# Paired C products on GpSimd and a third B product there, in a selective state-space scan

## The edit

C products are made for two states in one instruction of 128x1024, at the odd steps, once the scan of the second state is done. States 8, 12 and 15 (before: 10 and 15) have their B product on GpSimd, at steps 0, 2 and 10 (before: 2 and 10), written in place into the row buffer `cc` instead of into a buffer of its own. ScalarE writes the decay of these states one step earlier. TensorE adds state n four steps after its step instead of three. The DMA spreads three B rows for each tile instead of two (the row count follows NB).

```diff
-LAG = 3
+LAG = 4
...
-POOL_B = (10, 15)
-AT_STEP = {2: 0, 10: 1}
+POOL_B = (8, 12, 15)
+AT_STEP = {0: 0, 2: 1, 10: 2}
...
-TURN = [n if n in POOL_B else n - LEAD + 0.5 for n in range(S)]
+TURN = [n - 1 if n in POOL_B else n - LEAD + 0.5 for n in range(S)]
...
-        dbp = sb("dbp", [P, NB, TB])
...
-                if not first:
-                    sp.wait_ge(dbp_done, (tau - 1) * NB)
                 sp.dma_start(cc[par][:, S:S + NB, :].rearrange("p n t -> p (n t)"),
...
                 pool.wait_ge(b_in[par], count * 16)
-                if not first:
-                    pool.wait_ge(scan_done, (g - 1) * S + POOL_B[k] + 1)
-                pool.tensor_tensor(dbp[:, k, :], cc[par][:, S + k, :], du[par][:, :], ALU.mult).then_inc(dbp_done, 1)
+                pool.wait_ge(du_done, g + 1)
+                pool.tensor_tensor(cc[par][:, S + k, :], cc[par][:, S + k, :], du[par][:, :],
+                                   ALU.mult).then_inc(dbp_done, 1)
...
-                if n % 4 == 0:
+                if n % 2 == 0:
+                    return
+                if n % 4 == 1:
                     pool.wait_ge(c_in[par][n // 4], count * 16)
                 pool.wait_ge(scan_done, c + 1)
                 if not first or n >= 8:
                     pool.wait_ge(sum_mm, c - 7)
-                pool.tensor_tensor(pr[:, n % 8, :], h[:, n, :], cc[par][:, n, :], ALU.mult).then_inc(prod_done, 1)
+                pair = slice((n - 1) % 8, (n - 1) % 8 + 2)
+                pool.tensor_tensor(pr[:, pair, :], h[:, n - 1:n + 1, :], cc[par][:, n - 1:n + 1, :], ALU.mult)\
+                    .then_inc(prod_done, 2)
...
-                    decay, inp = bbank[n % 4][:, :], dbp[:, POOL_B.index(n), :]
+                    decay, inp = bbank[n % 4][:, :], cc[par][:, S + POOL_B.index(n), :]
...
             def step(n, g, par, first):
-                if n in POOL_B:
-                    decay(n, g, par, first)
+                if n + 1 in POOL_B:
+                    decay(n + 1, g, par, first)
```

More of the change, by code:

```diff
@@ L1087, in _ @@
                         for n in range(K, S):
-                            step(n, g, s, None, False)
+                            step(n, g, s, b * PAIRS + i + 1, False)
                         for n in range(K):
```

## What the kernel has to compute

```python
delta = jax.nn.softplus(dt @ dt_proj_w.T + dt_proj_b)
A = -jnp.exp(A_log)

def step(h, t):
    d, b, c, xt = t
    h = h * jnp.exp(d[:, None] * A) + (d * xt)[:, None] * b[None, :]
    return (h, h @ c)
...
y = ys + xc * D
y = y * jax.nn.silu(z)
```

## Where the time went without the edit

| what | value |
|---|---|
| median of 3 runs | 11340.07 us (11336.38 to 11342.09) |
| profiled execution: time / span | 11337.67 us / 11335.8 us |
| granted TensorE clock, mean | 0.997 |
| TensorE / VectorE / ScalarE / GpSimd busy, whole span | 93% / 84% / 68% / 71% |
| the same in 8000 to 8530 us (state space) | 489.99 / 526.05 / 439.12 / 492.02 us of 530.00 |
| DMA share in that stretch | 0.46, at 178 GB/s |
| scans on VectorE, mean | 1264 ns, x3596 and 1272 ns, x513 |
| B products on VectorE, mean | 674 ns, x3597 |
| C products on GpSimd, mean | 1269 ns, x4109 |
| DMA of one tile's C rows, 4 parts, issue to landing | 8.1 us; of its B rows, issued behind them, 11.4 us |

### Profiler output for the unedited kernel

How to read it: one execution, slowest core, us unless ns; L and a number is a source line. 1 busy time by engine, 2 the same in 40 slices (tenths; PEclk the granted TensorE clock), 3 DMA queues, 4 the chain that set the end, 5 groups by cost and what they waited for, 6 DMA issues and landing times.

```text
span 11335.8 us, 162757 instructions
## 1 busy us (share of the span) xinstructions
PE 10489.1 (93%) x35816; PEld 3856.6 (34%) x35816; DVE 9567.2 (84%) x12496; ACT 7754.1 (68%) x12782; POOL 8090.8 (71%) x6558
## 2 busy tenths in 40 slices
PE   4999999999999899999999999999999999999998
PEld 1333333333333333333333333333333333333333
DVE  4555655555654699999999999999999999999999
ACT  2444344344443688888888888888888888888888
POOL 7242241340400599999999999999999999999999
PEclk9999999999999999999999999999999999999999
DMA  2011010010100344444444444444444444444444
GB/s 63 10 26 33 3 33 17 20 33 11 25 3 4 119 185 182 171 185 183 171 183 183 171 183 184 172 181 185 172 180 185 173 179 185 174 178 185 176 176 186
DMA packets 408765, 1435.32 MB, mean 127 GB/s; under 512 B 180386, under 2 KB 180514, under 8 KB 268198
## 3 DMA queue, kind: packets, MB, share of 16 engines
q1 hardware_dynamic: 408486, 1431.85, 33.7%
HBM read 1380.04 MB, written 51.62 MB: 126 GB/s over the span
## 4 chain that ended last, share of the span: by engine, by line
DVE 25%; issue 24%; PE 8%; ACT 5%; POOL 3%; DVEq 2%; POOLq 0%; ACTq 0%; DMA 0%; SPq 0%
DVE bbank L1145 11%; DVE h L1166 10%; POOL e L1042 3%; PE vbank L1349 2%; PE vbank L1348 2%; PE ybank L1400 2%; DVE qn L1135 2%; ACT L1223 1%; ACT sz L1220 1%; PE ubank L1352 1%; PE bbank L1390 1%; ACT da L1290 1%; ACT so L1258 1%; DVE dl L1124 1%; DVE yb L1131 1%
## 5 line engine op out<-in xcount | busy, mean ns | idle before, releaser
L1076 POOL TENSOR_TENSOR pr<-h,cc 128x512 f32<-128x512 f32 x4109 | 5153.2, 1269 | 542.9 <-DVE h L1166 542.9
L1166 DVE TENSOR_TENSOR_SCAN h<-da,h,bbank 128x512 f32<-128x512 f32 x3596 | 4504.8, 1264 | 0.0
L1400 PE MATMUL ybank<-pr,m_small 128*128 128x512 f32 x8212 | 4141.7, 595 | 0.7 <-POOL pr L1076 0.7
L1290 ACT ACTIVATE da<-dl,a 128x512 f32<-128x512 f32 x3599 | 2445.6, 713 | 148.8 <-DVE dl L1124 138.9
L339 DVE TENSOR_REDUCE mpart<-s 128x1 f32<-128x512 f32 x2048 | 1345.3, 686 | 1363.8 <-PE s L635 1357.7
L1145 DVE TENSOR_TENSOR bbank<-bbank,du 128x512 f32<-128x512 f32 x3597 | 2424.2, 674 | 4.3 <-POOL du L1046 2.5
L585 ACT ACTIVATE prob<-st 128x512 f32<-128x512 f32 x2048 | 1102.4, 595 | 1884.3 <-PE st L767 1850.8
L1390 PE MATMUL bbank<-bcs,selb 96*128 96x512 bf16 x3598 | 1387.3, 386 | 474.1 <-DVE h L1166 457.9
L1400 PEld LDWEIGHTS ybank<-pr,m_small 128*128 128x128 f32 x8212 | 1519.5, 191 | 830.2 <-POOL pr L1076 378.8
L281 POOL TENSOR_TENSOR qm<-qf,qh 128x512 bf16<-128x512 f32 x56 | 64.9, 1158 | 2012.6 <-ACT qh L560 2012.6
L1390 PEld LDWEIGHTS bbank<-bcs,selb 96*128 96x128 bf16 x3598 | 345.4, 96 | 2191.9 <-DVE h L1166 1790.1
(11 more groups left out here) (159 smaller groups left out, 12532.5 us busy)
## 6 DMA issues: line engine op xcount, KB each, us to landing
cc<-c_rows SPq DMA_DIRECT2D x1032, 1024.0 KB, 8.1
cc<-c_rows SPq DMA_DIRECT2D x258, 512.0 KB, 11.4
upw<-up SPq DMA_DIRECT2D x260, 256.0 KB, 10.2
xin<-x SPq DMA_DIRECT2D x128, 512.0 KB, 6.4
out<-ot SPq DMA_DIRECT2D x256, 128.0 KB, 2.3
zw<-zn_tokens SPq DMA_DIRECT2D x780, 32.0 KB, 10.5
c_rows<-crows SPq DMA_DIRECT2D x258, 36.0 KB
zn_tokens<-znb SPq DMA_DIRECT2D x64, 128.0 KB, 2.0
```

The source lines that it names most:

```text
L1076: pool.tensor_tensor(pr[:, n % 8, :], h[:, n, :], cc[par][:, n, :], ALU.mult).then_inc(prod_done, 1)
L1166: dve.tensor_tensor_scan(h[:, n, :], decay, inp, h[:, n, TB - 1:TB], ALU.mult, ALU.add).then_inc(scan_done, 1)
L1290: act.activation(to, dl[par][:, :], ACT.Exp, scale=a[:, n:n + 1]).then_inc(da_done, 1)
L1400: pe.matmul(ybank[:, :], w("ident"), pr[:, n % 8, :], start=False, stop=(n == S - 1))\
```

## On the chip

The kernel now needs 0.65% more time.

The changed kernel took 11413.9 us (median of 4 runs, 11411.52 to 11414.5) against 11338.88 us of the kernel before in the same sessions: ratio 1.0065, 95% interval [1.005, 1.008]. It is slower by 75 us, or 0.29 us in each of some 257 tiles. The span of its profiled execution is 11412.9 us.

What follows compares the result with a forecast made beforehand. VectorE was taken to bound the kernel: 29.2 us a tile, less 0.80 (B product and ScalarE wait), plus 0.41 for the gate product, gives 28.8. Over 258 tiles that is about 100 us less: 11240 us, range 11130 to 11325.

Steps and rivals of the forecast that it cites:

- VectorE sets the pace: Stretch where the change acts: VectorE is busy 526 of 530 us, and a tile takes 29.2 us.
- a B product is worth 0.58 us: VectorE, each tile: one B product is removed, 0.58 us from its start to that of the scan behind it.
- the earlier decays end the wait for ScalarE: GpSimd-fed scans on VectorE: their wait for ScalarE, 4.0 us in 18.1 tiles, should end, saving 0.22 us each.
- the gate product would wait 0.41 us for the sum of the states: VectorE's gate product: LAG 4 puts state 15's sum behind the step 3 spread, giving back some 0.41 us.
- GpSimd is off the path with little to catch up in: GpSimd, each tile: with a third B product its work comes to 27.7 us, just under VectorE's 28.4.
- counter-case: GpSimd: double product gains nothing, about 29 us a tile, `du` some 0.6 us late; about 11390 us; chance of slower 0.10.

## Looking back

### Why the prediction was wrong

The forecast was 11240 us, 100 us less than the kernel before; the changed kernel took 11413.9 us, 75 us more (11338.88 us before, in the same sessions).

**The main cause.** The change takes 0.59 us of work from VectorE in each tile and puts two waits in its place: scan 8 starts 0.71 us late, because ScalarE writes the decay of state 8 too late (11.1 us of idle time in 18 tiles), and the gate product starts 0.44 us late, because TensorE finishes the sum of the states one step later. VectorE's busy time in a 530 us stretch fell from 526.05 to 512.22 us. The waits of one tile, 1.15 us, less the 0.27 us that the kernel before waited, are more than the 0.59 us saved; 0.29 us over 257 tiles is the 75 us. With nothing altered but the decays of the three GpSimd states, written three steps ahead instead of one, the wait of the scans was 0 and the kernel took 11264.82 us, 0.9933 of the time before. So the late decay turned a gain into a loss: with it gone, and the gate product's wait still there, the kernel is faster than before.

**That VectorE sets the pace, and that a B product is worth 0.58 us: held.** The old tile of 29.29 us, less 0.59 for the B product and 0.27 for the old wait, plus the two new waits of 0.71 and 0.44, gives 29.58 us; a tile took 29.57.

**That the earlier decays end the wait for ScalarE, 0.22 us a tile: this is the step that failed.** It was read from the decay of state 10, ahead of whose scan VectorE sat idle for 0.44 us in every second tile (a delay of 0.54 us), and taken as true of any state. For state 10 it is true: with 10, 12 and 15 as the GpSimd states, no scan waited for its decay. State 8 is due two steps sooner. ScalarE works off, without a gap, everything that the convolution releases: table load, `xc`, the gate, another table load, decays, the softplus chain. At step 7 it is still at it; in one tile decay 8 started at 8025.33 us and ended at 8026.01, where the scan was due at 8025.43. As an ordinary decay, written four steps ahead, it would have been written at step 4, ahead of that chain: becoming a GpSimd state moved it three steps back, and "one step ahead" moved it only one forward from its own step. The sign of the term was wrong: +0.44 us a tile against the kernel before (0.71 less 0.27) where -0.22 was counted. That is 0.66 us a tile, 170 us, about the whole miss.

**That the gate product would wait 0.41 us for the sum of the states, held up by the lag of four steps: held.** It was 0.44 us late. With the longer lag alone in the old kernel, single products and all, it was 0.46 us late and the kernel took 11420.49 us; so the lag makes this wait, not the double product. With nothing else altered the lag couldn't be taken back: at 3, TensorE waited for the pair of states 12 and 13, ScalarE's run behind the convolution began 0.5 us later, decay 8 with it, and the kernel took 11549.12 us.

**That GpSimd is off the path with little to catch up in: held, narrowly.** The double product took 2358 ns, against the 2352 ns that the forecast used, and from 8000 to 8530 us of the changed kernel no VectorE instruction waited on GpSimd. Ahead of `du` stands one more instruction than the forecast named: besides cv, l2 and two double products also a B product, 1.27 us. The Trainium skill's page "GPSIMD Engine Reference" (section "Elementwise — side-by-side cycle accounting") states 4497 ns for an addition of two 2048-element rows, at about 2.6 cycles an element; at the page's 1.2 GHz that is an estimate of 2.17 ns an element. This trace agrees for products: 1269 ns for 512 elements and 2358 ns for 1024 are 2.13 ns an element apart, so a pair saves only 0.18 us of two singles. With state 10 in place of 8 the decay was in time, but an unbroken GpSimd chain of 12.0 us made `du` 0.42 us late, the sum was 0.7 us late, and the kernel took 11411.74 us, no better. The forecast's counter-case (a double product that gains nothing, and `du` 0.6 us late for it) is thus half real: the double product does gain, but for another choice of states `du` is late all the same.

**What the forecast didn't see at all** is the table load. In the kernel before, ScalarE's load of the silu table stood ahead of its wait for the convolution in every second tile, and scan 10 waited for its decay in the other tiles; in the changed kernel the load stands behind the wait in all. Put ahead by hand, the changed kernel took 11359.92 us, 54 us less, and still lost to the kernel before. It is a part of the lateness of decay 8 and not its main cause: `xc` came 1.29 us earlier, the decay only 0.21 us, as ScalarE then waited for TensorE. With that and the lag of 3 together the kernel took 11312.68 us, 101 us less than the changed kernel, where each of the two edits by itself gave 54 us less and 135 us more. The waits don't add up: a moved wait moves the due times of what follows in the same tile.

With the early decays, 0.57 us a tile are still lost at the gate product. Not tried: the early decays together with the table load by hand, with the lag of 3, or with another order of TensorE's last additions.

### What to carry to other kernels

When a change frees the engine that sets the pace, price each of its partners at the place where its result is now due, not by its share of busy time: ScalarE was 82% busy (433 of 530 us) and still late at one point in each tile. Ask of every operation that changes its class or its turn what stands ahead of it in its engine's order; here one group moved by two steps was worth 149 us. And don't add up waits of one loop: removing the first moves the due time of the next.

### What the runs showed of the hardware

A wait ahead of a table load hides or exposes it. Each load took 1283 ns; placed ahead of a wait of over 2 us it cost nothing, placed behind it the 1.28 us fell on what came next: `xc` started 1.29 us later, and the decay of state 8, farther down, 0.21 us later. A load ahead of the wait ended at 8010.79, and ScalarE then still waited 2.34 us for the convolution. The Trainium skill's page "ScalarE: Activation LUTs" (section "What ACT_TABLE_LOAD costs") gives 1283 ns for the load, which the trace shows too, and about 1380 ns of drain on top; the trace doesn't show the second: the load at 8013.47 was followed by `xc` at 8014.77, 1.30 us later, and the activation ahead of the next load started 0.82 us before it, with its own length of 0.81 us.
